# Attention step of a causal attention and mixture-of-experts block: side work laid out anew over the four slots of a step, shorter coefficient chains, all steps written out

### Which function is being tuned?

```python
def attn(target):                       # target = layernorm(x), without gain and offset
    qkv = target @ w_qkv
    q, k, v = split into 16 heads of 8
    scores = q @ k.T / sqrt(8), causal mask
    out = softmax(scores) @ v
    x = out @ w_proj + b_proj + target
    return layernorm(x) * ln_gamma + ln_beta

def ffn(tensor):                        # tensor = layernorm(x)
    probs = softmax(tensor @ Wr + br)
    topv, topi = top_k(probs, 2)
    h = relu(tensor @ W1[e] + b1[e])
    y = h @ W2[e] + b2[e]               # for the two chosen experts e
    return sum of topv * y

x = x + attn(layernorm(x))
x = x + ffn(layernorm(x))
```

### What does the change do?

The table EXTRA lays the side work out anew: two scatters in each slot, four of them now for the batch three steps back; LN3N1, T, V, C, COPY and the statistics, coefficients and applications of the norms stand at other places. The list of the drain follows. The coefficients of a norm take two instructions of GpSimd in place of four: VectorE adds epsilon to the variance and negates the mean right behind the statistics. The hardware loop over the middle steps is gone, and all steps are written out.

```diff
--- before.py
+++ after.py
@@ -57,36 +57,37 @@
 
 
 EXTRA = {
-    (0, 0): [("LOADX", 2), ("T", -2)],
-    (0, 1): [("W10", 0), ("KOUT", 1)],
+    (0, 0): [("LOADX", 2), ("LN3N1", -2)],
+    (0, 1): [("W10", 0), ("KOUT", 1), ("T", -2)],
     (0, 2): [("W12", 0), ("STA", 1)],
     (0, 3): [("XB0", -1), ("R", -2)],
+    (0, 4): [("SCATTER4", -3)],
     (0, 5): [("XB1", -1), ("TOP", -2)],
-    (0, 6): [("A", -1), ("W13", 0)],
+    (0, 6): [("A", -1), ("W13", 0), ("SCATTER5", -3)],
     (1, 0): [("PROJ", -1)],
-    (1, 2): [("STB", 1), ("C", -2), ("SCATTER0", -2), ("COPY", -2)],
-    (1, 3): [("SCATTER1", -2)],
-    (1, 5): [("LN2S0", -1), ("LN2S1", -1)],
-    (1, 6): [("LN2C", -1), ("SCATTER2", -2)],
-    (2, 0): [("LN1S0", 2), ("LN1S1", 2)],
-    (2, 1): [("LN1C", 2), ("SCATTER3", -2)],
-    (2, 2): [("LN2N0", -1)],
-    (2, 3): [("LN2N1", -1), ("X1A", -1)],
-    (2, 4): [("LN1N0", 2), ("LN1N1", 2), ("X1B", -1)],
-    (2, 5): [("LN3S0", -1)],
-    (2, 6): [("X", 2), ("LN3S1", -1)],
-    (3, 0): [("Q", 2), ("SCATTER4", -2), ("SCATTER5", -2)],
-    (3, 1): [("Q2", 2), ("RELOAD", 0)],
+    (1, 2): [("STB", 1), ("SCATTER6", -3)],
+    (1, 3): [("V", 1)],
+    (1, 4): [("LN2S0", -1), ("SCATTER7", -3), ("LEFT", -3)],
+    (1, 5): [("LN2S1", -1)],
+    (1, 6): [("LN2C", -1)],
+    (2, 0): [("C", -2), ("COPY", -2), ("LN2N0", -1)],
+    (2, 1): [("LN2N1", -1), ("SCATTER0", -2)],
+    (2, 2): [("LN1S0", 2), ("X1A", -1)],
+    (2, 3): [("LN1S1", 2)],
+    (2, 4): [("LN1C", 2), ("X1B", -1)],
+    (2, 5): [("LN1N0", 2), ("SCATTER1", -2)],
+    (2, 6): [("LN1N1", 2), ("X", 2)],
+    (3, 0): [("Q", 2), ("LN3S0", -1), ("SCATTER2", -2)],
+    (3, 1): [("Q2", 2), ("LN3S1", -1), ("RELOAD", 0)],
     (3, 2): [("K", 2), ("W11", 0), ("LN3C", -1), ("STORE1", -1)],
-    (3, 3): [("QOUT", 2), ("SCATTER6", -2)],
-    (3, 4): [("K2", 2), ("SCATTER7", -2)],
-    (3, 5): [("LN3N0", -1), ("LN3N1", -1)],
-    (3, 6): [("V", 1), ("LEFT", -2)],
+    (3, 3): [("QOUT", 2), ("SCATTER3", -2)],
+    (3, 4): [("K2", 2)],
+    (3, 6): [("LN3N0", -1)],
 }
 
 
 DRAIN = [
-    ("PVL", 1), ("T", -2), ("XB0", -1), ("PVL", 2), ("PVL", 3), ("OE", 0), ("R", -2), ("XB1", -1), ("N", 0),
+    ("PVL", 1), ("LN3N1", -2), ("SCATTER4", -3), ("T", -2), ("XB0", -1), ("SCATTER5", -3), ("PVL", 2), ("PVL", 3), ("OE", 0), ("R", -2), ("XB1", -1), ("SCATTER6", -3), ("SCATTER7", -3), ("N", 0),
     ("TOP", -2), ("A", -1), ("C", -2), ("SCATTER0", -2), ("COPY", -2), ("SCATTER1", -2), ("PROJ", -1), ("LN2S0", -1),
     ("LN2S1", -1), ("LN2C", -1), ("SCATTER2", -2), ("LN2N0", -1), ("LN2N1", -1), ("SCATTER3", -2), ("X1A", -1),
     ("X1B", -1), ("SCATTER4", -2), ("LN3S0", -1), ("LN3S1", -1), ("LN3C", -1), ("SCATTER5", -2), ("SCATTER6", -2),
@@ -190,7 +191,7 @@
         mv = sb("mv", [P, 3, NT, 2])
         veps = sb("veps", [P, 3, NT])
         rstd = sb("rstd", [P, 3, NT])
-        nmr0 = sb("nmr0", [P, 3, NT])
+        nmean = sb("nmean", [P, 3, NT])
         nmr = sb("nmr", [P, 3, NT])
 
 
@@ -366,12 +367,7 @@
 
             def has(b):
                 return lambda k: 0 <= b + k < B
-            for b in range(-2, 2):
-                step(b, b % 2, has(b))
-            with eng.Fori(1, B // 2 - 1) as i:
-                step(2 * i, 0, lambda k: True)
-                step(2 * i + 1, 1, lambda k: True)
-            for b in range(B - 2, B):
+            for b in range(-2, B):
                 step(b, b % 2, has(b))
             step(B, 0, None)
 
@@ -600,17 +596,13 @@
                         pool.tensor_tensor(parts[c][:, 2, :], resid[:, :], parts[c][:, 1, :], ALU.subtract).then_inc(s_lo, 1)
                     elif name in ("LN1C", "LN2C", "LN3C"):
                         n, j = b + k, int(name[2]) - 1
-                        pool.wait_ge(s_mv[j], held(pool, n + 1))
+                        pool.wait_ge(s_mv[j], held(pool, 2 * n + 2))
                         pool.wait_ge(s_norm[j], held(pool, n))
-                        pool.tensor_scalar(veps[:, j, :], mv[:, j, :, 1], EPS, None, ALU.add).then_inc(s_coef[j], 1)
-                        pool.wait_ge(s_coef[j], held(pool, 4 * n + 1))
                         pool.tensor_tensor(rstd[:, j, :], veps[:, j, :], neg_half[:, :], ALU.pow).then_inc(s_coef[j], 1)
-                        pool.wait_ge(s_coef[j], held(pool, 4 * n + 2))
-                        pool.tensor_tensor(nmr0[:, j, :], mv[:, j, :, 0], rstd[:, j, :], ALU.mult).then_inc(s_coef[j], 1)
-                        pool.wait_ge(s_coef[j], held(pool, 4 * n + 3))
-                        pool.tensor_scalar(nmr[:, j, :], nmr0[:, j, :], -1.0, None, ALU.mult).then_inc(s_coef[j], 1)
+                        pool.wait_ge(s_coef[j], held(pool, 2 * n + 1))
+                        pool.tensor_tensor(nmr[:, j, :], nmean[:, j, :], rstd[:, j, :], ALU.mult).then_inc(s_coef[j], 1)
                         if j == 0 and isinstance(n, int) and n == 0:
-                            pool.wait_ge(s_coef[j], 4)
+                            pool.wait_ge(s_coef[j], 2)
                             for q in range(2):
                                 pool.memset(qs[64:P, q, :, :].rearrange("p h t -> p (h t)").bitcast(F32), 0.0).then_inc(s_zq, 1)
                                 pool.wait_ge(s_zq, q + 1)
@@ -644,7 +636,8 @@
                             rows[q][c][:, i, :], None).then_inc(s_sc[q], 16)
                     elif name == "LEFT":
                         n = b + k
-                        pool.wait_ge(s_sc[pb], held(pool, 64 * (n - pb) + 128))
+                        q = (pb + k) % 2
+                        pool.wait_ge(s_sc[q], held(pool, 64 * (n - q) + 128))
                 walk(has, do)
 
             steps(pool, step)
@@ -680,7 +673,7 @@
 
             def norm(j, n, dst, src, half):
 
-                act.wait_ge(s_coef[j], 4 * n + 4)
+                act.wait_ge(s_coef[j], 2 * n + 2)
                 for i in range(2 * half, 2 * half + 2):
                     last = act.activation(dst[:, i, :], src[:, i, :], ACT.Identity, bias=nmr[:, j, i:i + 1], scale=rstd[:, j, i:i + 1])
                 if half:
@@ -737,7 +730,7 @@
                     elif name in ("LN2N0", "LN2N1"):
                         norm(1, n, z, z, int(name[4]))
                     elif name in ("LN3N0", "LN3N1"):
-                        q = (pb + 1) % 2
+                        q = (pb + k) % 2
                         if isinstance(n, int):
                             act.wait_ge(s_sc[q], due(64 * (n - q)))
                         norm(2, n, rows[q][0][:, :, 0:D], x1w, int(name[4]))
@@ -832,9 +825,6 @@
                 last.then_inc(s, 1)
 
             def step(b, pb, has):
-                if has is not None and has(0):
-                    last_use[0] = (s_v, b + 1)
-
                 def pv(slot, j, gm, kb, pvp):
                     pe.wait_ge(s_sel, 4 * slot + kb + 1)
                     if kb == 0:
@@ -1100,11 +1090,14 @@
                         if not half:
                             return
                         last.then_inc(s_stat[j], 1)
-                        dve.wait_ge(s_coef[j], held(dve, 4 * n))
+                        dve.wait_ge(s_coef[j], held(dve, 2 * n))
                         dve.wait_ge(s_stat[j], held(dve, n + 1))
                         for i in range(NT):
                             last = dve.bn_aggr(mv[:, j, i, :], stats[:, j, i, :])
                         last.then_inc(s_mv[j], 1)
+                        dve.wait_ge(s_mv[j], held(dve, 2 * n + 1))
+                        dve.tensor_scalar(veps[:, j, :], mv[:, j, :, 1], EPS, None, ALU.add)
+                        dve.tensor_scalar(nmean[:, j, :], mv[:, j, :, 0], -1.0, None, ALU.mult).then_inc(s_mv[j], 1)
                         if j == 0 and isinstance(n, int) and n == 0:
                             prepare()
                     elif name == "PROJ":
```

### What does the profiler show before the change?

How to read it: one execution, slowest core, us unless ns; L and a number is a source line. 1 busy time by engine, 2 the same in 40 slices (tenths; PEclk the granted TensorE clock), 3 DMA queues, 4 the chain that set the end, 5 groups by cost and what they waited for, 6 DMA issues and landing times.

```text
span 666.4 us, 17040 instructions
## 1 busy us (share of the span) xinstructions
PE 519.3 (78%) x4293; PEld 342.8 (51%) x4326; DVE 448.7 (67%) x1402; ACT 379.7 (57%) x915; POOL 366.1 (55%) x577
## 2 busy tenths in 40 slices
PE   2168999998798798898797997511599999999930
PEld 0034445454454354354353552211589999989930
DVE  4357767878679579678577783436267777767726
ACT  4316776876776676777676767420255555555520
POOL 7113444754875875865765848574144545454544
PEclk9999999999999899999899998755599999999985
DMA  2434334243243243343376402732222222222228
GB/s 78 107 98 115 102 106 120 89 117 103 87 127 98 82 125 95 105 118 84 100 219 164 128 3 66 246 133 80 50 56 66 59 60 67 59 60 60 60 90 288
DMA packets 61937, 67.79 MB, mean 102 GB/s; under 512 B 8402, under 2 KB 52245, under 8 KB 59456
## 3 DMA queue, kind: packets, MB, share of 16 engines
q1 hardware_dynamic: 56128, 58.22, 31.5%
q0 software_dynamic: 4608, 8.47, 4.0%
q10 hardware_dynamic: 1152, 0.53, 0.3%
HBM read 44.63 MB, written 21.12 MB: 99 GB/s over the span
## 4 chain that ended last, share of the span: by engine, by line
PE 41%; issue 15%; DVE 13%; DMA 13%; POOL 11%; ACT 4%; SPq 1%; POOLq 1%; DVEq 1%; ACTq 0%
DMA result_rows<-yg,ydest 9%; PE pO L843 8%; PE pU L873 7%; PE pS L859 6%; PE pU L991 4%; PE pS L1001 4%; PE pM L831 3%; PE pU L877 3%; POOL pr L595 3%; POOL routed_rows L642 2%; PE pM L921 2%; POOL rstd L607 2%; ACT yg L789 1%; DMA ks<-k_parts 1%; PE pM L946 1%
## 5 line engine op out<-in xcount | busy, mean ns | idle before, releaser
L699 ACT ACTIVATE pr<-pS 128x512 f32<-128x512 f32 (+1 forms) x352 | 188.3, 559 | 81.1 <-PE pS L859 73.4
L873 PE MATMUL pU<-ks,qs 96*128 96x512 bf16 (+3 forms) x512 | 115.9, 307 | 24.2 <-DMA ks<-k_parts 17.5
L655 POOL DMA_INDIRECT result_rows<-yg,ydest x80 | 79.2, 990 | 96.0 <-ACT yg L789 81.1
L843 PE MATMUL pO<-pr,va 128*9 128x512 f32 (+3 forms) x1024 | 94.6, 442 | 26.2 <-POOL pr L595 21.7
L595 POOL TENSOR_SCALAR_AFFINE_SELECT pr<-pr 128x512 f32<-128x512 f32 x128 | 81.2, 638 | 58.5 <-ACT pr L699 56.6
L1062 DVE TENSOR_REDUCE nmax<-pU 128x2 f32<-128x1024 f32 x64 | 78.4, 1225 | 50.1 <-PE pU L877 48.0
L859 PE MATMUL pS<-qs,ks 128*128 128x256 bf16 (+3 forms) x480 | 107.5, 298 | 5.1 <-ACT pr L699 4.2
L642 POOL DMA_INDIRECT routed_rows<-rows,dest x64 | 65.6, 1025 | 53.6 <-DVE res_row L1180 33.8
L1001 PE MATMUL pS<-qs,xnT 128*128 x640 | 87.2, 280 | 0.2 <-issue 0.2
L873 PEld LDWEIGHTS pU<-ks,qs 96*128 96x128 bf16 x512 | 45.5, 99 | 80.5 <-issue 29.9
L877 PE MATMUL pU<-maskneg,identb 128*128 128x256 bf16 (+1 forms) x320 | 82.1, 257 | 0.0
(11 more groups left out here) (168 smaller groups left out, 852.4 us busy)
## 6 DMA issues: line engine op xcount, KB each, us to landing
ks<-k_parts SPq DMA_DIRECT2D x48, 192.0 KB
qs<-q_parts SPq DMA_DIRECT2D x16, 384.0 KB
xg<-routed_rows SPq DMA_DIRECT2D x80, 65.0 KB, 1.9
w1s<-L_ffn_W SPq DMA_DIRECT2D x4, 1024.0 KB, 6.5
ks<-result_rows SPq DMA_DIRECT2D x8, 512.0 KB, 6.7
q_parts<-parts SPq DMA_DIRECT2D x16, 192.0 KB
k_parts<-parts SPq DMA_DIRECT2D x16, 192.0 KB, 2.7
qs<-q_parts SPq DMA_DIRECT2D x16, 192.0 KB
```

Source lines behind the costliest of these rows:

```text
L655: pool.indirect_dma_start(results[:, :], bass.IndirectOffsetOnAxis(ap=ydest[q][:, 0:1], axis=0), yg[q % 2][:, :], None, bounds_check=2 * B ...
L699: act.activation(prob_of[kb][:, h:h + nh, :], pS[:, (g + i) % 2, 0:nh * QN[kb]].rearrange("p (h q) -> p h q", h=nh), ACT.Exp, scale=SCALE) ...
L843: last = pe.matmul(pO[32 * h:32 * h + HD + 1, kb * P:T], va[pvp][:, kb, G * gm + h, :], prob_of[kb][:, h, :], start=(kb == 0), stop=(kb == ...
L873: pe.matmul(dst, qs[0:MROW, p1, h, qt * P:(qt + 1) * P], ks[0:MROW, p1, h, 0:(qt + 1) * P], start=start, stop=False, skip_group_check=True)
```

### How fast was the old version?

| | |
|---|---|
| median of 3 runs | 671.26 us (667.61 to 677.35) |
| the profiled execution | 668.21 us, span 666.4 us |
| TensorE busy | 519.3 us (78% of the span) |
| VectorE busy | 448.7 us (67%) |
| ScalarE busy | 379.7 us (57%) |
| GpSimd busy | 366.1 us (55%) |
| indirect scatters of routed rows (L642) | 64, 65.6 us busy |
| masks (L595) | 128, 81.2 us busy |

### What was expected?

The prediction took TensorE to bound the attention steps, with a hole where PV waits for GpSimd's masks. It summed 671 - 14 (masks) + 1 (VectorE) to about 658 us, with 648 to 669 us holding it 8 times in 10.

### Faster or slower?

Run time went up by 4.1%.

The changed kernel takes 697.52 us (median of 4 runs, 696.33 to 700.76) against 669.9 us before: ratio 1.0406, 95% interval 1.0358 to 1.0454. It is slower by 4.1%. Comparisons are between fast runs; the kernel before, timed again beside the experiments, had 669.6 us beside the two last ones made (LN1 alone as before, and the short chains) and 672.4 us beside the others, so kernels from the two sets are best compared by their ratios.

The account below looks back on a forecast made before the run.

Parts of the forecast that it names:

- the sum: Whole kernel: 671 us, less 14 us for masks, plus 1 us for small VectorE work, about 658 us.
- 14 us back from TensorE's waits for masks: Attention steps: PV products wait less for GpSimd's masks, 2 us recovered on each of seven steps, 14 us.
- a scatter's price: GpSimd's in-order list: each scatter ahead of a mask counted at 1.03 us, some also waiting for their batch's routing.
- strongest way to the other side: Scatters and late chain precede other slots' masks or reductions, moving TensorE's wait; longer code adds stalls: 675 us; slower given 0.05.
- 2 of 3.7 us a step: Attention steps: 19.0 us of TensorE's mask waits over about 5.2 steps is 3.7 us each; 2 us taken as recovered.
- Writing the steps out: Middle steps: removes register work, but stretches already written out show no clear gain, so nothing was counted.
- The short chains: Norm coefficients on GpSimd: two 0.24 us instructions fewer per chain; in the drain two chains about 0.4 us shorter each.
- 1 us back for VectorE: VectorE: two short added instructions for each norm take back perhaps 1 us, as it is busy 6.4 to 10.8 of 12.
- Two readings of the change: C and first scatters move one or two places later; in the drain LN3N1 and four scatters precede T, net nothing.

### Why was the prediction wrong?

The forecast was 658 us, within 648 to 669; measured were 697.52 us.

- **The main cause had no term in the sum.** The change put LEFT, GpSimd's wait until all eight scatters of a batch have landed, right behind the eighth scatter. The prediction counted 14 us back from TensorE's waits for masks and nothing for this wait. Before, it stood two places later, where nearly all had landed: in three middle steps GpSimd then idled 0.24, 0.34 and 0.77 us for it, and only ahead of the last mark 4.9 us. In the changed kernel GpSimd stands idle there for 5.26, 5.52, 5.19 and 6.51 us in four steps and 1.40 us in a fifth. Moving only this wait to the end of the step brought 697.5 back to 671.5 us; moving only this wait up in the kernel before brought 672.4 to 696 us (ratio 1.0341).
- **It took a scatter's price to be its issue**, 1.03 us on GpSimd. The trace of the kernel before had the other price: the median scatter lands 2.8 us after its issue, the slowest 7.1 us. What a wait pays is the landing of its own scatter and not the median: the eighth one is now issued 0.2 us behind five loads of Q and K in four of the steps and lands after 6.1 to 7.4 us, and where no such loads stand ahead of it, after 2.3 us. That the loads delay it is read from these times; no run moved the loads. The Trainium skill, "DMA: Bandwidth & Descriptors", section "Anatomy of one DMA — SWDGE (gpsimd) path", puts a fixed cost of about 2 us on each such transfer, most of it the confirmation that the last byte has been written. The shortest landing here, 2.3 us, agrees; the median and the 6 to 7 us behind loads are higher.
- **How an idle GpSimd became 5 to 8 us a step.** Behind that wait stood the masks and LN2's coefficients, and ScalarE's next instruction needed the coefficients, so the exponentials, in their turn in ScalarE's list, stopped for 6 us, and with them the scores. In the step looked at TensorE idled 2.5 and 3.0 us, and the granted clock was 0.50 (1.2 GHz) from within the second of these until some 289 us, about 6 us, in which products took up to 1.6 times as long. Over the seven steps TensorE's 2461 matmul records took 301.3 us, against 291.4 us for the same records with the wait put late.
- **LN1's new place had no term either.** The prediction named moved waits in its strongest way to the other side, with 675 us, and that is the kind of thing that happened, but it named scatters and a late chain as the cause. It also gave longer straight-line code stalls of its own, and writing out was faster. LN1 is now applied at places 5 and 6 of slot 2, and its transposes stand at 6. TensorE reaches them first and waits 1.9 us for xn in each of five steps, with the scores of the next slot behind it in its list; the lead-in, too, is 4 us longer. With the wait late, putting LN1 back (applied at place 4, its statistics and coefficients earlier too) took 671.5 to 659.7 us, 12 us by time and 10 by ratio. LN2, applied right behind its coefficients, cost 1.6 us more (659.7 to 658.1), which is not clear of the spread.
- **The masks: right in size, mostly by other causes.** The prediction wanted 2 of 3.7 us a step from TensorE's wait for masks. From 124 to 380 us this wait went from 19.0 to 6.9 us in the changed kernel, a little over 2 us a step. But with the old layout kept, writing out alone took it to 9.3 us and the short chains to 4.5 us, so the agreement is partly luck: much of the fall is not from the moved scatters. In the changed kernel other waits came instead, for ScalarE, 22.2 us.
- **Writing the steps out was counted as nothing; it gives 16 us** (672.4 to 656.0 us, ratio 0.9767 with an interval of 0.9698 to 0.9836). The prediction had compared stretches that were already written out, but they hold other work. The gaps between the small GpSimd instructions of one chain shrank from 0.13 to 0.16 us in the loop to 0.06 to 0.09 us, and TensorE's wait for masks from about 4 to 2.3 us a step. The Trainium skill, "Runtime: NRT & Kernel Launch", section "Instruction fetch mechanics", says that a taken branch stalls the engine when its target isn't among the instructions that it holds. TensorE's timeline across the turn of the loop, from 237.8 to 246.6 us, shows no such hole, and the gain is spread over the steps. That the register work for the waits is its source is argued, not shown.
- **The short chains: right in kind, too small in size.** The prediction gave them about 0.4 us each in the drain alone and took 1 us back for VectorE. A chain is 0.65 us shorter written out (0.86 us against the loop). With the steps written out they gave 4 us by ratio and 7 us by time (656.0 to 649.0), and TensorE's wait for masks, which stand behind chains on GpSimd, fell by 4.8 us between 124 and 380 us.
- **Two readings of the change were off.** The routing work C and the first scatter moved five and six places later, not one or two, and in the drain one scatter comes in ahead of T, not four. Neither entered the sum as a price.

Together: written out and with short chains the kernel comes from 670 to 649 us; the new layout with its wait out of the way brings it back to 671.5, of which LN1 is 10 to 12 us; and the wait for landed scatters brings it to 697.5. Still open are the 9 us by which the relaid kernel with a late wait and norms as before (658.1) stays behind the old layout with the same chains (649.0). In that kernel TensorE waits 10.8 us for row maxima from 124 to 380 us, against 5.2 us in the old layout, which may be part of it; it wasn't tried apart.

### What carries over to other kernels?

When work is moved in an in-order list, list the waits that move with it and price each by its own time: a wait for a transfer to land costs the landing (2.3 to 8.6 us here), not the issue (1.0 us), and everything behind it in that engine's list, and in the lists of those that need it, waits too. Look also at what other transfers are issued just ahead: here a scatter behind five loads took 6 to 7 us to land and one without them 2.3 us. Keep a place or two of slack between a producer and its consumer on another engine, above all ahead of TensorE; here that distance was worth 10 to 12 us. A change of several parts is forecast part by part: here two parts gained about 20 us, and the third lost about 48.

### What did the runs show of the hardware?

With the steps written out the kernel was 2.3% faster than with four of them in a hardware loop, with the same arithmetic. The gap between dependent GpSimd instructions that wait on each other through a semaphore was 0.13 to 0.16 us with the count in a register and 0.06 to 0.09 us with a constant. A scatter from GpSimd issued 0.2 us behind five loads from SyncE landed after 6.1 to 7.4 us, and one without such loads after 2.3 us. The granted clock of TensorE was still 1.00 after an idle time of 2.47 us, fell to 0.50 within the next one, of 3.03 us, and was back at 1.00 by 290 us, after the engine had multiplied without a break since 285.04 us.
